# Query and key projections of an adaLN block: splits moved from GpSimd to VectorE and ScalarE, gate tiles loaded later

## The edit

ScalarE reads PSUM twice, once into h_tmp and once into the rounded ht_h. VectorE makes the low half of the input chunk and of the query/key weight tile; GpSimd has no work in this stage and keeps the low halves of w_v, w_o and five MLP tiles. The gate tiles (GA), of which three were loaded and summed in the last query/key steps, are all loaded behind w_v. The normalised input is made in two column halves, with one token tile of four on ScalarE instead of two. The counts of modulation tiles in the places behind the stage stay as they are (2, 4, then 1, 1, 0, 0, 1, 1, 2, 1 in the eight heads, 2, then all that is left).

```diff
--- before.py
+++ after.py
@@ -48,7 +48,7 @@
 PROBS = 2
 PT_RING = 3
 
-XN_ACT = (1, 3)
+XN_ACT = (1,)
 
 
 MLP_TILES = []
@@ -71,15 +71,12 @@
 
 
 
-GA_EARLY = 3
 NORM2 = [("mod", (j, k)) for k in range(DK) for j in (CB, SB)]
 STREAM = []
 for _k in range(DK):
-    STREAM += [("w", _k), ("mod", (CA, _k)), ("mod", (SA, _k))]
-    if _k >= DK - GA_EARLY:
-        STREAM.append(("mod", (GA, _k - DK + GA_EARLY)))
+    STREAM += [("mod", (CA, _k)), ("mod", (SA, _k)), ("w", _k)]
 STREAM += [("w", V0 + n) for n in range(N_V)]
-STREAM += [("mod", (GA, k)) for k in range(GA_EARLY, DK)]
+STREAM += [("mod", (GA, k)) for k in range(DK)]
 BEFORE_O = 11
 STREAM += NORM2[:BEFORE_O]
 STREAM += [("w", O0 + n) for n in range(N_O)]
@@ -105,7 +102,14 @@
 
 def lo_on_pool(n):
 
-    return n < MLP0 + EARLY_MLP
+    return V0 <= n < MLP0 + EARLY_MLP
+
+
+def lo_count(n):
+
+    if lo_on_pool(n):
+        return n - V0 + 1
+    return n + 1 if n < V0 else V0 + n - MLP0 - EARLY_MLP + 1
 
 
 def block_program(nc, x_in, c_in, key_pos, q_pos, w_mod, w_qk, w_v, w_o, w_mlp, b_qk, b_v, b_o, out):
@@ -207,7 +211,7 @@
         mod_read, mod_mult, mod_sum = sem("mod_read"), sem("mod_mult"), sem("mod_sum")
         mod1_ready, ga_ready, mod2_ready, gb_ready = sem("mod1_ready"), sem("ga_ready"), sem("mod2_ready"), sem("gb_ready")
         w_hi, lo_pool, lo_dve, w_used = sem("w_hi"), sem("lo_pool"), sem("lo_dve"), sem("w_used")
-        xn_shift, xn_by_act, xn_ready, ht_full, ht_evac, h_hi, h_lo = sem("xn_shift"), sem("xn_by_act"), sem("xn_ready"), sem("ht_full"), sem("ht_evac"), sem("h_hi"), sem("h_lo")
+        xn_shift, xn_by_act, xn_ready, ht_full, ht_evac, h_lo = sem("xn_shift"), sem("xn_by_act"), sem("xn_ready"), sem("ht_full"), sem("ht_evac"), sem("h_lo")
         q_hi, q_lo, k_hi, k_lo = sem("q_hi"), sem("q_lo"), sem("k_hi"), sem("k_lo")
         v_full, v_hi, v_lo = sem("v_full"), sem("v_hi"), sem("v_lo")
         vsum_full, vsum_ready = sem("vsum_full"), sem("vsum_ready")
@@ -241,10 +245,7 @@
 
         def wait_split(engine, n):
 
-            if lo_on_pool(n):
-                engine.wait_ge(lo_pool, n + 1)
-            else:
-                engine.wait_ge(lo_dve, n - MLP0 - EARLY_MLP + 1)
+            engine.wait_ge(lo_pool if lo_on_pool(n) else lo_dve, lo_count(n))
 
         def tile_done(engine, item):
 
@@ -322,11 +323,6 @@
                 G.tensor_tensor(vals[:, :, HD * h:HD * h + HD], pv_parts[:, h % 2, :, 0, :], pv_parts[:, h % 2, :, 1, :],
                                 ALU.add).then_inc(vals_ready, 1)
 
-            for k in range(DK):
-                weight_lo(k)
-                pool.wait_ge(h_hi, k + 1)
-                G.tensor_tensor(ht_l[:, k, :], h_tmp[:, k % 2, :], ht_h[:, k, :].bitcast(F32), ALU.subtract
-                                ).then_inc(h_lo, 1)
             for n in range(V0, O0):
                 weight_lo(n)
             pool.wait_ge(s_ready, 1)
@@ -384,20 +380,22 @@
 
             act.wait_ge(s_full, 1)
             A(s_row[:], ps[:, 0:2, :].rearrange("p b c -> p (b c)"), ACT.Silu).then_inc(s_ready, 1)
-            weight_hi(0)
-            for t in XN_ACT:
-                act.wait_ge(xn_shift, 1)
-                A(xn[:, t, :], x_sb[:, t, :], ACT.Identity, bias=rt[:, t:t + 1], scale=rs[:, 1, t:t + 1]
-                  ).then_inc(xn_by_act, 1)
+            act.wait_ge(xn_shift, 1)
+            for half in range(2):
+                for t in XN_ACT:
+                    c = slice(512 * half, 512 * half + 512)
+                    A(xn[:, t, c], x_sb[:, t, c], ACT.Identity, bias=rt[:, t:t + 1], scale=rs[:, 1, t:t + 1]
+                      ).then_inc(xn_by_act, 1)
 
             for k in range(DK):
-                if k:
-                    weight_hi(k)
+                weight_hi(k)
                 act.wait_ge(ht_full, k + 1)
                 act.wait_ge(mod1_ready, k + 1)
                 if k >= 2:
                     act.wait_ge(h_lo, k - 1)
                 A(h_tmp[:, k % 2, :], ps[:, 6 + k % 2, :], ACT.Identity, bias=mod_c[:, SA, k:k + 1],
+                  scale=mod_c[:, CA, k:k + 1])
+                A(ht_h[:, k, :], ps[:, 6 + k % 2, :], ACT.Identity, bias=mod_c[:, SA, k:k + 1],
                   scale=mod_c[:, CA, k:k + 1]).then_inc(ht_evac, 1)
             for n in range(V0, O0):
                 weight_hi(n)
@@ -569,6 +567,11 @@
                 V.scalar_tensor_tensor(out=t, in0=t, scalar=1.0, in1=s_row[:], op0=ALU.mult, op1=ALU.mult,
                                        accum_out=mod_c[:, j, k:k + 1]).then_inc(mod_read, 1)
 
+            def weight_lo(n):
+                hi, lo = split_of(n)
+                dve.wait_ge(w_hi, n + 1)
+                V.tensor_tensor(lo, slot(("w", n)), hi.bitcast(F32), ALU.subtract).then_inc(lo_dve, 1)
+
             def bound_gate(j, ready):
                 g = mod_c[:, j, :]
                 V.drain()
@@ -592,10 +595,12 @@
             layer_stats(0, TT)
             V.scalar_tensor_tensor(out=rt[:], in0=mv[:, :, 0], scalar=-1.0, in1=rs[:, 1, :], op0=ALU.mult, op1=ALU.mult
                                    ).then_inc(xn_shift, 1)
-            for t in range(TT):
-                if t not in XN_ACT:
-                    V.tensor_scalar(xn[:, t, :], x_sb[:, t, :], mv[:, t, 0:1], rs[:, 1, t:t + 1], ALU.subtract, ALU.mult
-                                    ).then_inc(xn_ready, 1)
+            for half in range(2):
+                for t in range(TT):
+                    if t not in XN_ACT:
+                        c = slice(512 * half, 512 * half + 512)
+                        V.tensor_scalar(xn[:, t, c], x_sb[:, t, c], mv[:, t, 0:1], rs[:, 1, t:t + 1], ALU.subtract,
+                                        ALU.mult).then_inc(xn_ready, 1)
             dve.wait_ge(s_ready, 1)
 
             done = [0]
@@ -610,14 +615,12 @@
                 V.drain()
                 V.tensor_scalar(mod_c[:, CA, k:k + 1], mod_c[:, CA, k:k + 1], 1.0, None, ALU.add).then_inc(mod1_ready, 1)
 
-            mod1(0)
             for k in range(DK):
+                mod1(k)
+                weight_lo(k)
                 dve.wait_ge(ht_evac, k + 1)
-                V.tensor_copy(ht_h[:, k, :], h_tmp[:, k % 2, :]).then_inc(h_hi, 1)
-                if k + 1 < DK:
-                    mod1(k + 1)
-                    if k + 1 >= DK - GA_EARLY:
-                        mods(1)
+                V.tensor_tensor(ht_l[:, k, :], h_tmp[:, k % 2, :], ht_h[:, k, :].bitcast(F32), ALU.subtract
+                                ).then_inc(h_lo, 1)
 
             dve.wait_ge(small_loaded, 64)
             for s in range(OWN):
@@ -742,11 +745,6 @@
             normalise(1)
             mlp_input(1)
 
-            def weight_lo(n):
-                hi, lo = split_of(n)
-                dve.wait_ge(w_hi, n + 1)
-                V.tensor_tensor(lo, slot(("w", n)), hi.bitcast(F32), ALU.subtract).then_inc(lo_dve, 1)
-
             def ahead(i, n):
                 j = 3 * i + EARLY_MLP + n
                 if j < N_MLP:
@@ -800,10 +798,11 @@
             def input_transpose(k):
                 if k >= 2:
                     pe.wait_ge(ht_evac, k - 1)
+                if k % 4 == 0:
+                    half = k // 4
+                    pe.wait_ge(xn_by_act, len(XN_ACT) * (half + 1))
+                    pe.wait_ge(xn_ready, (TT - len(XN_ACT)) * (half + 1))
                 for t in range(TT):
-                    if k == 0:
-                        by, order = (xn_by_act, XN_ACT) if t in XN_ACT else (xn_ready, [u for u in range(TT) if u not in XN_ACT])
-                        pe.wait_ge(by, order.index(t) + 1)
                     last = transpose(ps[:, 6 + k % 2, P * t:P * t + P], xn[:, t, P * k:P * k + P], ident[:])
                 last.then_inc(ht_full, 1)
 
```

## The program it belongs to

```python
mod = (silu(c) @ wmod)                       # c (4,1024), wmod (1024, 6*1024)
sa, ca, ga, sb, cb, gb = split(mod, 6)       # ga, gb: |.| at least 0.25, sign kept
h = layernorm(x) * (1 + ca) + sa             # x (4,512,1024)
q, k, v = split(h @ w_qkv.T + b_qkv, 3)      # 8 heads of 64
attn = softmax over keys of causal(k q^T); vals = attn @ v
x = x + ga * (vals @ w_o.T + b_o)
h = layernorm(x) * (1 + cb) + sb
x = x + gb * ((silu(h @ W_gate.T) * (h @ W_up.T)) @ W_down.T)   # F = 2752
```

## Where the time went without the edit

| | before |
|---|---|
| time, median of 3 (range) | 375.68 us (370.9 to 376.44) |
| the profiled execution: its own time / span of its slowest core | 377.11 us / 375.3 us |
| busy: PE, DVE, ACT, POOL | 332.7, 268.7, 162.7, 112.1 us |
| DMA in the whole span | 71.35 MB, mean 190 GB/s |
| 29 to 49 us: DVE busy, POOL busy, DMA rate | 16.5 and 18.6 of 20 us, 267 to 315 GB/s |
| 103 to 120 and 120 to 140 us: DMA rate | 223 and 116 GB/s |
| 103 to 160 us: DVE busy | 46.7 of 57 us |
| w_o tiles, issue to landing (median of 4) | 8.4 us |
| w_mod tiles, issue to landing (median of 48) | 7.1 us |

### Profiler output for the unedited kernel

How to read it: one execution, slowest core, us unless ns; L and a number is a source line. 1 busy time by engine, 2 the same in 40 slices (tenths; PEclk the granted TensorE clock), 3 DMA queues, 4 the chain that set the end, 5 groups by cost and what they waited for, 6 DMA issues and landing times.

```text
span 375.3 us, 4656 instructions; the slowest of 8 cores (364.7 to 375.3 us)
## 1 busy us (share of the span) xinstructions
PE 332.7 (89%) x1660; PEld 279.3 (74%) x1660; DVE 268.7 (72%) x437; ACT 162.7 (43%) x300; POOL 112.1 (30%) x60
## 2 busy tenths in 40 slices
PE   3049976899799997995999999999999999999994
PEld 1038765777588894675998888888888888888883
DVE  2787799569977896869666667777765665666525
ACT  2143321374347783502364445544554545554420
POOL 0239978894900598834100000000000000000002
PEclk9999999888868885756688889999999999999999
DMA  7998989983593264981038777888886556620003
GB/s 192 307 348 283 271 254 294 297 304 112 162 284 116 70 207 133 294 252 42 14 79 262 209 212 240 269 240 244 244 271 191 152 189 173 185 96 0 2 0 112
DMA packets 20330, 71.35 MB, mean 190 GB/s; under 512 B 2642, under 2 KB 2642, under 8 KB 20308
## 3 DMA queue, kind: packets, MB, share of 16 engines
q1 hardware_dynamic: 20308, 71.07, 62.1%
HBM read 70.01 MB, written 1.05 MB: 189 GB/s over the span
## 4 chain that ended last, share of the span: by engine, by line
PE 72%; DVE 16%; POOL 3%; DMA 3%; issue 2%; DVEq 2%; ACT 1%; SPq 0%; ACTq 0%; POOLq 0%
PE ps L1007 20%; PE ps L796 10%; PE ps L1008 10%; PE ps L797 9%; PE ps L798 9%; DVE raw L569 9%; PE ps L1020 4%; DMA x_sb<-x_in 3%; PE ps L953 2%; PE ps L878 1%; PE ps L1022 1%; PE ps L919 1%; PE ps L909 1%; POOL ht_l L328 1%; PE ps L910 1%
## 5 line engine op out<-in xcount | busy, mean ns | idle before, releaser
L1007 PE MATMUL ps<-h,mlp_w 128*128 128x512 f32 x312 | 112.6, 403 | 0.0
L1008 PE MATMUL ps<-h,mlp_w 128*128 128x256 f32 x312 | 88.4, 283 | 0.0
L748 DVE TENSOR_TENSOR mlp_w<-raw,mlp_w 128x1024 fp32r<-128x1024 f32 x60 | 73.4, 1223 | 15.1 <-ACT mlp_w L376 15.1
L569 DVE SCALAR_TENSOR_TENSOR raw<-raw,s_row 128x1024 f32<-128x1024 f32 x43 | 71.6, 1689 | 0.0
L1007 PEld LDWEIGHTS ps<-h,mlp_w 128*128 128x128 f32 x312 | 59.9, 192 | 14.2
L376 ACT CAST mlp_w<-raw 128x1024 fp32r<-128x1024 f32 x65 | 67.6, 1047 | 0.0
L1008 PEld LDWEIGHTS ps<-h,mlp_w 128*128 128x128 f32 x312 | 60.2, 193 | 0.8
L360 POOL TENSOR_TENSOR y_sb<-y_sb,x_sb 128x512 f32<-128x512 f32 x2 | 2.6, 1281 | 183.6 <-DVE y_sb L786 183.6
L304 POOL TENSOR_TENSOR aw_l<-raw,aw_h 128x1024 fp32r<-128x1024 f32 x16 | 45.3, 2837 | 13.3 <-ACT aw_h L376 13.3
L796 PE MATMUL ps<-ht_h,aw_h 128*128 128x256 f32 (+1 forms) x64 | 24.0, 376 | 11.3 <-POOL ht_l L328 11.3
L796 PE MATMUL ps<-mlp_w,a_h 128*128 128x512 f32 x84 | 33.6, 399 | 0.0
(11 more groups left out here) (150 smaller groups left out, 631.1 us busy)
## 6 DMA issues: line engine op xcount, KB each, us to landing
raw<-w_mlp SPq DMA_DIRECT2D x65, 512.0 KB, 5.3
raw<-w_mod SPq DMA_DIRECT2D x48, 512.0 KB, 7.1
raw<-w_qk SPq DMA_DIRECT2D x8, 512.0 KB, 11.4
x_sb<-x_in SPq DMA_DIRECT2D x4, 512.0 KB, 7.5
raw<-w_v SPq DMA_DIRECT2D x4, 512.0 KB, 8.3
raw<-w_o SPq DMA_DIRECT2D x4, 512.0 KB, 8.4
y_out<-y_sb SPq DMA_DIRECT2D x4, 256.0 KB, 2.5
ga_row<-key_pos SPq DMA_DIRECT2D x1, 256.0 KB, 8.5
```

The source lines that it names most:

```text
L569: V.scalar_tensor_tensor(out=t, in0=t, scalar=1.0, in1=s_row[:], op0=ALU.mult, op1=ALU.mult, accum_out=mod_c[:, j, k:k + 1]).then_inc(mod_ ...
L748: V.tensor_tensor(lo, slot(("w", n)), hi.bitcast(F32), ALU.subtract).then_inc(lo_dve, 1)
L1007: mm(ps[:, bank, :], wh[:, c], h2[:, k].rearrange("p s a t -> p (s a t)"), start=k == 0, stop=False)
L1008: last = mm(pair_half(ps[:, bank, :], 0), wl[:, c], h2[:, k, :, 0, :], start=False, stop=k == DK - 1)
```

## Timing with the edit

The edit cost 0.71% of the run time.

The changed kernel takes 376.46 us (median of 42 runs), the kernel before 376.58 us in the same runs. The ratio is 1.0071, with a 95% interval of 1.0041 to 1.0101: slower, by 0.7%. Of the two profiled executions the changed kernel's is the shorter one: in that of the kernel before, four cores (2, 3, 6, 7) stood at a granted clock of 0.50 without a break from 49 to 62 us until 208 to 221 us. So the pair of profiles tells where time was won and lost up to the MLP, and not where the 0.7% lie.

What follows compares the result with a forecast made beforehand. VectorE was taken to bound the kernel where the change acts, just above TensorE's 4.63 us a step. Terms -8.5 - 1 + 4 + 2 = -3.5 us gave about 372 us; predicted 371.5 us, 8 times in 10 between 364 and 378 us.

Steps and rivals of the forecast that it cites:

- the stage: Query/key stage: VectorE bounds a step at 4.8 to 5.1 us, and TensorE's last step ends 8 to 9 us earlier.
- The six sums behind the stage: Modulation sums just after the query/key stage: they meet less GpSimd work, worth another 1 us.
- the loads of w_o: Heads: the first w_o tile's load waits for a sum now in head 4; ScalarE stands still about 4 us.
- the late sums: Ahead of the first residual: three sums left for the end delay VectorE by 3.7 us or more, 2 us counted.
- slower case: Heads and end: each w_o tile stops ScalarE a full landing, late sums take 3.11 us; 384 us; over 2% slower: 0.08.
- The sum: Whole kernel: gains and losses from the query/key stage to the first residual total -3.5 us, to about 372 us.

## Review

### Why the prediction was wrong

**Main cause.** Three gate sums were moved behind the query/key stage, while the number of sums in each later place stayed, so that every sum from there on came three places later. With those three tiles loaded and summed in the stage again, and all else of the change kept, the kernel took 366.89 us, ratio 0.9714 to the kernel before; with them late it is at 1.0071. So 3.6%, some 13 us, hangs on the places of three tiles (each kernel was compared with the kernel before, not the two with each other). It comes in three ways, told below: ScalarE waits for the w_o tiles, four sums instead of one stand beside GpSimd's work ahead of the residual, and on half of the cores TensorE's clock falls. The same move made in the old kernel alone made it slower, ratio 1.0114 (median 383.76 us of four runs, 379.56 to 390.29), with the same waits for w_o (6.95 and 5.77 us on its slowest core) and the same late sums (three of 3.43 us), and with the clock at 0.50 for at most 3.0 us from the gates to the first w_o tile. So the order of the sums costs by itself.

**Right in kind, too small in size: the stage.** The prediction had VectorE bound a step at 4.8 to 5.1 us and the stage end 8 to 9 us earlier. A step took 4.80 us; the stage ended 11.9 us earlier in the mean of the cores. The prediction had reckoned with 5.1 us a step, and with a first sum 1 us later than before; it came 1.3 us earlier (19.0 instead of 20.2 us, mean of the cores). The low half of a weight tile took 1.22 us on VectorE, as it did elsewhere before. The six sums behind the stage were to gain another 1 us; they took 9.9 instead of 13.9 us, and 4.9 us were gained by the time the gates were bounded.

**Right in kind, too small in size: the loads of w_o.** The prediction saw that the first tile of w_o, the weights of the output projection, reuses the ring slot of a modulation sum that now falls in head 4, and counted 4 us for one wait of ScalarE, which rounds the tile. There were two waits, on the slowest core 6.99 us for the first tile and 5.38 us for the third, whose slot hangs on the sum of head 5 in the same way (6.0 to 8.2 and 4.2 to 6.3 us on the eight cores). The first wait delayed head 5, and with it the sum that frees the slot for the third tile: the two stood one behind the other in the chain of waits. The stretch from the bounding of the gates after head 1 to the first w_o tile grew from 11.0 to 19.3 us, and the later heads by another 2.0 us that the sum had no term for. With the w_o tiles two places earlier in the order of loads that stretch was 11.2 us, and the kernel was about 5.6 us faster than the changed one (ratios 0.9923 and 1.0071).

**The step that failed most: the late sums.** The prediction had three more sums ahead of the first residual "delay VectorE by 3.7 us or more", at 1.2 us each, and counted 2 us of it. Four sums took 11.5 us instead of one of 1.2 us, and the stretch from the last low half of the transposed values to the first MLP product grew by 6.5 us. The rest of the 10.3 us fell on time that VectorE had in hand before, when the residual waited for TensorE. The price of 1.2 us was taken where GpSimd was idle, but this place lies beside GpSimd's four low halves of the first MLP tiles. The prediction had the right price, 3.11 us for a sum beside GpSimd, and used it only for its slower case. With GpSimd held back until the sums were done, four full sums took 4.9 us and the first MLP product started 6.0 us earlier than in the changed kernel.

**The sum.** Its terms were -8.5 - 1 + 4 + 2 = -3.5 us. By the starts of the same instructions before and after they were -11.9 - 4.9 + 8.3 + 2.0 + 6.5 = 0.0 us at the first MLP product. The gains were put 7.3 us too small and the losses 10.8 us too small; that the forecast of 371.5 us still came within 5 us of the measured 376.46 us is luck. The time lies in the range of 364 to 378 us, but the forecast went about 4 us below the kernel before, and it is slower by 0.7%. Where these 0.7% lie behind the first MLP product's start was not found. The slower case that the prediction described, w_o waits of a full landing and late sums at 3.11 us, is near to what happened (two of the four tiles waited, the sums took 3.42 us); its price of 384 us left out how much the stage had gained.

**Not foreseen: the clock.** On four cores of the changed kernel TensorE ran through heads 2 to 4 at a granted clock of 0.50. These heads took about 5 us longer there than on the other four (20.8 to 22.2 against 16.3 to 17.3 us from the gates to the first w_o tile), and the time is that of the slowest core. In the kernel before, four cores were at 0.50 in this place too, and it cost them 1.2 us (11.6 against 10.4 us). In the 4 us in which the clock fell TensorE was busy only 1.46 us on the slowest core: it had stood idle for 3.68 us. The Trainium skill, page "TensorE: Matmul & The Clock Gate", Part 1, says that an idle array falls to 1.2 GHz and that activity releases it; the trace agrees with the fall. It shows no release while TensorE was busy in all of 100 to 114 us; the clock stayed at 0.50 until 129.5 us, and there the measurement decides. The low clock came up with the w_o tiles two places earlier too (granted 0.50 from 100 us on two cores of eight, 13.5 against 10.4 us), but with the gate tiles back in the stage no core took more than 10.9 us from the gates to the first w_o tile. So some of the 13 us of the main cause is clock, on the cores that set the time; how much was not taken apart by a run. The waits without it are seen on the four cores that kept their clock, 17.0 us against 10.3 us. Why some cores fall and others not stays open: the three other cores that fell had been idle for 1.56 to 1.67 us, and two that kept their clock there for 1.57 and 1.62 us. The waits for w_o are not what starts it: on core 0 it was there at 100 us, and the first wait began at 113.6 us.

### What to carry to other kernels

When work is added in front of a list whose consumers have fixed counts, every later item moves: go through the ring and ask, for each later load, which item frees its slot and in which place that item now falls. Price a moved VectorE instruction in the place to which it moves, with what GpSimd does there, and not by the row of its old place. Check gains in an early stage at the next points where all engines meet; here 16.8 us were in hand at the gates and none at the MLP.

### What the runs showed of the hardware

A VectorE instruction with two operands in SBUF waited for whole GpSimd instructions: a sum over 16 columns took 0.17 us alone, and 2.38, 2.45 and 4.82 us beside GpSimd low halves of some 2.4 us. The Trainium skill, page "SBUF — State Buffer", section "SBUF: two separate sides", says that the port pair shared by the two is "an exclusive lock, not a bandwidth split", held for a whole instruction; these rows agree. A TENSOR_SCALAR over 8 columns, with one operand in SBUF, was held up too: 2.22 us beside GpSimd's low halves, 0.17 us without them. The waiting went both ways: beside full sums GpSimd's four low halves took 13.14 us, beside sums over 16 columns 10.17 us. So making the sums shorter bought little for the sums themselves, 11.5 to 10.9 us for the four, and holding GpSimd back did: 11.5 to 4.9 us.
